# Keys and values of layer 1 projected for all batches ahead of its attention loop, with the router's turned rows and products in buffers of their own

**Profile.** How to read it: one execution, slowest core, us unless ns; L and a number is a source line. 1 busy time by engine, 2 the same in 40 slices (tenths; PEclk the granted TensorE clock), 3 DMA queues, 4 the chain that set the end, 5 groups by cost and what they waited for, 6 DMA issues and landing times.

```text
span 1071.3 us, 21305 instructions
## 1 busy us (share of the span) xinstructions
PE 912.1 (85%) x6168; PEld 782.9 (73%) x6169; DVE 535.7 (50%) x1576; ACT 490.1 (46%) x1216; POOL 341.7 (32%) x592
## 2 busy tenths in 40 slices
PE   3899999999996499999999996598787787739995
PEld 2677787877875399999999995477676676627774
DVE  1677877878775322222222221378656666723332
ACT  1355555655553245444444442245344343326663
POOL 5134444454443111111111111233444434423432
PEclk9999999999999699999999998689898989859998
DMA  4442433423212311011011001122212222032330
GB/s 110 120 111 62 98 108 82 118 75 84 71 46 80 112 43 40 26 39 36 30 39 35 28 19 41 46 68 67 81 50 76 56 71 58 26 105 89 103 101 29
DMA packets 120289, 71.82 MB, mean 67 GB/s; under 512 B 76566, under 2 KB 114063, under 8 KB 120216
## 3 DMA queue, kind: packets, MB, share of 16 engines
q1 hardware_dynamic: 111336, 52.01, 18.9%
q0 software_dynamic: 6816, 16.92, 4.5%
q10 hardware_dynamic: 2064, 2.00, 0.6%
HBM read 48.39 MB, written 24.34 MB: 68 GB/s over the span
## 4 chain that ended last, share of the span: by engine, by line
PE 75%; DVE 8%; issue 6%; ACT 4%; POOL 3%; DMA 1%; ACTq 1%; SPq 1%; POOLq 0%; DVEq 0%
PE ps L1116 16%; PE ps L1127 16%; PE ps L930 6%; PE ps L871 6%; PE ps L903 6%; PE ps L938 4%; PE ps L885 3%; PE ps L914 3%; PE ps L959 3%; PE ps L888 3%; PE ps L986 2%; DVE scratch L1217 2%; DVE scratch L1213 2%; PE ps L974 2%; PE ps L1102 2%
## 5 line engine op out<-in xcount | busy, mean ns | idle before, releaser
L1116 PEld LDWEIGHTS ps<-scratch 128*128 128x128 f32 x1560 | 186.5, 194 | 19.1 <-issue 11.0
L1116 PE MATMUL ps<-scratch 128*128 128x128 f32 x1560 | 192.2, 279 | 6.2 <-ACT scratch L797 5.7
L1127 PE MATMUL ps<-w2sb,scratch 128*128 x780 | 184.6, 383 | 0.5 <-ACT scratch L805 0.5
L805 ACT ACTIVATE scratch<-ps,b1T 128x128 f32<-128x128 f32 x390 | 109.0, 378 | 116.0 <-PE ps L1127 114.1
L1127 PEld LDWEIGHTS ps<-w2sb,scratch 128*128 128x128 f32 x780 | 142.2, 190 | 21.9 <-issue 1.3
L608 POOL DMA_INDIRECT x_between_layers<-scratch,token_i x39 | 38.4, 984 | 264.5 <-DVE scratch L1453 257.8
L1445 DVE TENSOR_SCALAR scratch<-scratch 128x256 f32<-128x256 f32 x78 | 32.9, 422 | 169.0 <-PE ps L1102 158.0
L785 ACT ACTIVATE scratch<-w1sb 128x256 f32 (+1 forms) x117 | 69.6, 625 | 88.5 <-PE ps L1116 70.2
L871 PE MATMUL ps<-scratch,wq 128*128 128x256 f32 x256 | 77.4, 456 | 33.8 <-ACT scratch L634 32.2
L647 ACT ACTIVATE scratch<-scratch 128x616 f32<-128x616 f32 x96 | 68.7, 716 | 78.2 <-DVE scratch L1218 76.2
L523 POOL DMA_INDIRECT slot_rows<-xres,slot_i x64 | 65.6, 1024 | 73.2 <-DVE slot_i L1309 60.4
(11 more groups left out here) (156 smaller groups left out, 1391.5 us busy)
## 6 DMA issues: line engine op xcount, KB each, us to landing
scratch<-slot_rows SPq DMA_DIRECT2D x78, 130.0 KB, 2.1
w1sb<-in_L_ffn_w_dram SPq DMA_DIRECT2D x16, 512.0 KB, 4.1
w2sb<-in_L_ffn_w_dram SPq DMA_DIRECT2D x13, 512.0 KB, 5.2
xres<-in_x_dram SPq DMA_DIRECT2D x16, 256.0 KB, 5.2
xres<-x_between_layers SPq DMA_DIRECT2D x16, 256.0 KB, 3.1
scratch<-in_ctx_dram SPq DMA_DIRECT2D x32, 77.0 KB
v_rows<-scratch SPq DMA_DIRECT2D x32, 77.0 KB
w1sb<-in_L_ffn_W_dram SPq DMA_DIRECT2D x16, 128.0 KB, 2.2
```

The source lines that it names most:

```text
L805: ins = act.activation(f_hT[:, n, :], ps[:, 2 * r + n // 4, (n % 4) * P:(n % 4 + 1) * P], ACT.Gelu, bias=b1T[:, n, bass.ds(e, 1)])
L1116: ins = pe.matmul(ps[:, 2 * r + n // 4, (n % 4) * P:(n % 4 + 1) * P], w1_tile[:, k, n * P:(n + 1) * P], f_xT[:, k, :], start=(k == 0), sto ...
L1127: ins = pe.matmul(ps[:, 6, 0:D], f_hT[:, k, :], flat(w2sb[:, bass.ds(e * KC + k, 1), :]), start=False, stop=(k == KC - 1))
```

**Starting point.**

- median of the timed runs: 1070.3 us (1069.31 to 1071.88)
- the profiled execution: 1073.1 us, span in the trace 1071.3 us
- TensorE busy: 912.1 us, 85% of the span
- VectorE, ScalarE, GpSimd busy: 535.7, 490.1, 341.7 us
- mean granted TensorE clock: 0.93 of full speed
- layer 0 attention, then its FFN: to about 380 us, then to 657 us
- layer 1: ahead of its loop, attention loop, router's end and FFN: from 657 us, from 697 us, from about 938 us
- TensorE in L871 waiting for ScalarE in L634 (700 to 905 us): 31.9 us in 11 waits
- projection of one batch's keys, L885, 790 to 832 us: 0.85 us
- granted clock from 650 to 665, 665 to 680, 680 to 695, 710 to 730 us: 0.89, 0.50, 0.73, 1.00

**Task.**

```python
def _L1_xattn_ref(q, k, v, mask, wq_kernel, wq_bias, wk_kernel, wk_bias, wv_kernel, wv_bias):
    B, S, D, H = (4, 512, 256, 8)
    DEPTH = D // H
    ...
    qp = q @ wq_kernel + wq_bias
    kp = k @ wk_kernel + wk_bias
    vp = v @ wv_kernel + wv_bias
    qh, kh, vh = (_split_heads(qp), _split_heads(kp), _split_heads(vp))
    scores = jnp.einsum('bhsd,bhtd->bhst', qh, kh) * scale
    scores = scores + mask[:, None, :, :] * jnp.asarray(-1000000000.0, scores.dtype)
    attn = jax.nn.softmax(scores, axis=-1)
    out = jnp.einsum('bhst,bhtd->bhsd', attn, vh)
    ...
x = x + jnp.tanh(g_xattn[0]) * _L0_xattn_ref(_layernorm(x, axis=-1), ctx_1024, ...)
x = x + jnp.tanh(g_ffn[0]) * _L0_ffn_ref(_layernorm(x, axis=-1), ...)
x = x + jnp.tanh(g_xattn[1]) * _L1_xattn_ref(_layernorm(x, axis=-1), ctx_1024, ctx_1024, mask_BxSxS2_ff0, ...)
x = x + jnp.tanh(g_ffn[1]) * _L1_ffn_ref(_layernorm(x, axis=-1), ...)
```

**Modification.** In layer 1 the context of all batches is loaded in one transfer at the start of layer 0's FFN, and ahead of the attention loop eight pairs of batches are turned, and their keys and values projected, through banks 4, 5 and 6 in place of 7. ScalarE adds the key bias and keeps all keys in SBUF; VectorE adds the value bias for a pair at a time; values go to a place in DRAM for each batch. In the loop the per-batch turning, projection and readout are gone, and GpSimd makes the masked keys from the stored ones. In both layers the router's turned rows get a buffer of their own (`rT`), its products stand in bank 6 instead of bank 2, and the waits and the order of the steps around it are changed to suit.

```diff
+KT0 = 16 * D
+CT1 = KT0 + NC * NB * Z
+VS1 = CT1 + 2 * NC * 2 * Z
...
-LG0 = GZ
+LG0 = 16 * 17
...
-        v_dram = {L: nc.dram_tensor(f"v_rows{L}", (2, VROWS[L] + VPADS, D // ATT[L]["H"]), F32, kind="Internal").ap() for L in (0, 1)}
+        v_dram = {L: nc.dram_tensor(f"v_rows{L}", (2 if L == 0 else NB, VROWS[L] + VPADS, D // ATT[L]["H"]), F32, kind="Internal").ap() for L in (0, 1)}
...
+        kT_all = w2_flat[:, KT0:CT1].rearrange("p (c n) -> p c n", c=NC)
+        cT_pair = [w2_flat[:, CT1 + q * 4 * Z:CT1 + (q + 1) * 4 * Z].rearrange("p (c n) -> p c n", c=NC) for q in range(2)]
+        v_pair = [w2_flat[0:Z, VS1 + q * 2 * D:VS1 + (q + 1) * 2 * D] for q in range(2)]
...
+                if L == 1 and b >= PAIRS:
+                    sp.wait_ge(A["cT_ps", 1], b - PAIRS + 1)
...
             def store_v(L, b):
-                sp.wait_ge(A["v_evac", L], b + 1)
-                wait(sp, A["v_loaded", L], 16 * V_LOADS[L] * (b - 1))
                 d = D // ATT[L]["H"]
-                sp.dma_start(v_dram[L][b % 2, 0:VROWS[L], :].rearrange("(h z) d -> z h d", z=Z),
-                             vst.rearrange("z (h d) -> z h d", d=d)).then_inc(A["v_stored", L], 16)
+                if L == 0:
+                    sp.wait_ge(A["v_evac", 0], b + 1)
+                    wait(sp, A["v_loaded", 0], 16 * V_LOADS[0] * (b - 1))
+                    slot, src = b % 2, vst
+                else:
+                    sp.wait_ge(A["v_evac", 1], b // 2 + 1)
+                    if b % 2 == 0:
+                        wait(sp, A["v_stored", 1], 16 * b)
+                    slot, src = b, v_pair[b // 2 % 2][:, b % 2 * D:(b % 2 + 1) * D]
+                sp.dma_start(v_dram[L][slot, 0:VROWS[L], :].rearrange("(h z) d -> z h d", z=Z),
+                             src.rearrange("z (h d) -> z h d", d=d)).then_inc(A["v_stored", L], 16)
 
             def load_v(L, b):
-                sp.wait_ge(A["v_stored", L], 16 * (b + 1))
+                sp.wait_ge(A["v_stored", L], 16 * (b + 1) if L == 0 else 32 * (b // 2 + 1))
...
+                    sp.dma_start(xres[0:Z, 2 * PAIRS:NT, 0:D], ctx_in.rearrange("b z d -> z b d")).then_inc(A["ctx_loaded", 1], 16)
...
                     sp.wait_ge(F["y_sb", 0], SLOT_TILES)
-                    load_ctx(1, 0)
+                    load_biases(1)
                     rows_back(sp, 0)
-                    load_batch(1, 0, with_ctx=False)
-                load_biases(L)
-                if L == 0:
-                    sp.wait_ge(zeros_made, 1)
-                    for v, n in ((v_dram[0], 0), (v_dram[1], 1)):
-                        sp.dma_start(v[:, VROWS[n]:VROWS[n] + VPADS, :].rearrange("s r d -> r s d"),
-                                     pad_rows[0:VPADS, 0:2 * (D // ATT[n]["H"])].rearrange("r (s d) -> r s d", s=2)).then_inc(v_padded, 16)
-                for b in range(1, NB + 1):
-                    if b < NB:
-                        load_batch(L, b)
-                    store_v(L, b - 1)
-                    load_v(L, b - 1)
-                    if L == 1:
-                        load_mask(b - 1)
-                    if b == NB - 1:
-                        sp.wait_ge(bias_split, L + 1)
-                    load_weights(L, b - 1)
+                    for b in range(3):
+                        load_batch(1, b, with_ctx=False)
+                    for b in range(NB):
+                        store_v(1, b)
+                        if b == 1:
+                            load_v(1, 0)
+                            load_mask(0)
+                    sp.wait_ge(bias_split, 2)
+                    for b in range(NB):
+                        if b > 0:
+                            load_v(1, b)
+                            load_mask(b)
+                        if b + 3 < NB:
+                            load_batch(1, b + 3, with_ctx=False)
+                        load_weights(1, b)
...
+                def make_kbd(b):
+                    pool.wait_ge(A["kT_sb", 1], b // 2 + 1)
+                    wait(pool, A["s_ps", 1], U * (b - 1))
+                    k = kT_all[:, :, b * Z:(b + 1) * Z]
+                    pool.tensor_tensor(kbd[b % 2][:, :, 0:2 * Z].rearrange("p c (h z) -> p c h z", h=2),
+                                       k.unsqueeze(2).broadcast_to([P, NC, 2, Z]),
+                                       headmask[1][:].unsqueeze(1).unsqueeze(3).broadcast_to([P, NC, 2, Z]), ALU.mult
+                                       ).then_inc(A["kbd_done", 1], 1)
...
                     frame_v()
+                    make_kbd(0)
                     rstd_batch(0)
+                    make_kbd(1)
                     scale_mask(0)
                     rstd_batch(1)
                     build_v(0)
@@ -588,6 +629,9 @@
                     for b in range(NB):
                         if b + 1 < NB:
                             scale_mask(b + 1)
+                        if b + 2 < NB:
+                            make_kbd(b + 2)
+                        if b + 1 < NB:
                             build_v(b + 1)
                         if b > 0:
...
-                    wait(act, R["lg_ps", L], b - 2 if L == 0 else b - 3)
...
                 def rT_evac(k):
                     act.wait_ge(R["xT_ps", L], k + 1)
-                    wait(act, A["q_ps", L], upto(k + (3 if L == 0 else 4), NB))
                     wait(act, R["lg_ps", L], k)
-                    act.activation(xT.rearrange("p a b -> p (a b)"), ps[:, 7, :], ACT.Copy).then_inc(R["xT_sb", L], 1)
-
-                cT_evac(0)
-                x_apply(0)
-                xT_evac(0)
-                q_evac(0)
-                if L == 0:
+                    act.activation(rT.rearrange("p a b -> p (a b)"), ps[:, 7, :], ACT.Copy).then_inc(R["xT_sb", L], 1)
...
+                def cT_pair_evac(p):
+                    act.wait_ge(A["cT_ps", 1], p + 1)
+                    wait(act, A["kv_ps", 1], p - 1)
+                    act.activation(cT_pair[p % 2].rearrange("p a b -> p (a b)"), ps[:, 4, 0:4 * Z], ACT.Copy).then_inc(A["cT_sb", 1], 1)
+
+                def kT_evac(p):
+                    act.wait_ge(A["k_ps", 1], p + 1)
+                    for f in range(NC):
+                        ins = act.activation(kT_all[:, f, 2 * p * Z:2 * (p + 1) * Z], ps[:, 5, f * 2 * Z:(f + 1) * 2 * Z], ACT.Identity,
+                                             bias=bk[:, f:f + 1])
+                    ins.then_inc(A["kT_sb", 1], 1)
...
+                    cT_pair_evac(0)
+                    for p in range(PAIRS):
+                        if p + 1 < PAIRS:
+                            cT_pair_evac(p + 1)
+                        kT_evac(p)
+                        if p == 2:
+                            x_apply(0)
+                        if p == 3:
+                            xT_evac(0)
+                        if p == 4:
+                            q_evac(0)
+                            x_apply(1)
+                        if p == 5:
+                            xT_evac(1)
+                        if p == 6:
+                            exp_unit(0, 0)
+                            q_evac(1)
...
-                    if b < NB - 3:
-                        cT_evac(b + 3)
...
                 def project_q(b):
-                    ctx_turned = 1 if b == 0 else 2 if L == 1 and b == 1 else min(b + 2, NB)
-                    pe.wait_ge(A["cT_sb", L], ctx_turned)
+                    if L == 0:
+                        pe.wait_ge(A["cT_sb", 0], 1 if b == 0 else min(b + 2, NB))
...
+                def turn_ctx_pair(p):
+                    pe.wait_ge(A["ctx_loaded", 1], 16)
+                    wait(pe, A["cT_sb", 1], p)
+                    for c in range(NC):
+                        for q in range(2):
+                            at = (2 * c + q) * Z
+                            ins = pe.transpose(ps[:, 4, at:at + Z], xres[0:Z, 2 * (PAIRS + p) + q, c * P:(c + 1) * P], ident[0:Z, 0:Z])
+                    ins.then_inc(A["cT_ps", 1], 1)
+
+                def project_kv_pair(p):
+                    src = cT_pair[p % 2]
+                    pe.wait_ge(A["cT_sb", 1], p + 1)
+                    wait(pe, A["kT_sb", 1], p)
+                    if p == 0:
+                        pe.wait_ge(const_loaded, consts_there[1])
+                        pe.wait_ge(F["y_sb", 0], SLOT_TILES)
+                    for f in range(NC):
+                        for k in range(NC):
+                            ins = pe.matmul(ps[:, 5, f * 2 * Z:(f + 1) * 2 * Z], wk[:, k, f * P:(f + 1) * P], src[:, k, :],
+                                            start=(k == 0), stop=(k == NC - 1))
+                    ins.then_inc(A["k_ps", 1], 1)
+                    wait(pe, A["v_evac", 1], p)
+                    for q in range(2):
+                        for k in range(NC):
+                            ins = pe.matmul(ps[0:Z, 6, q * D:(q + 1) * D], src[:, k, q * Z:(q + 1) * Z], wv[:, k, :],
+                                            start=(k == 0), stop=(k == NC - 1))
```

(161 more changed lines are left out.)

48 lines of the change are left out of this document (17 added, 31 removed).

**Estimate beforehand.** It took layer 1's attention loop as bound by TensorE's chain past bank 7, waiting for ScalarE, with no engine full. 1070.3 us less 35 (steady batches) and 3 (first two), plus 6 ahead of the loop: 1038 us, range 1027 to 1053 us.

**Outcome.** Change in run time: -2.5%.

The changed kernel took 1043.88 us (median of four runs, 1041.39 to 1047.11) against 1070.69 us beside it: a ratio of 0.9752, with a 95% interval of 0.9722 to 0.9782, or 26.8 us less. In a second set of runs on another occasion it took 1044.42 us against 1075.80 us, a ratio of 0.9717 (0.9694 to 0.974). Between the two profiled executions the span fell by 31.7 us; that is more than the medians differ by, because the profiled execution after, 1041.39 us, is the fastest of its four and the one before, 1073.1 us, lies above all four of the timed ones.

What follows compares the result with a forecast made beforehand.

Steps and rivals of the forecast that it cites:

- a ring of VectorE and GpSimd: Layer 1's attention loop: expert choice, indirect stores, scaled mask and next softmax end last after the change; 13.6 us a batch.
- the late batches: Last batches of layer 1's loop before the change, without key work: period 12.5 us, VectorE waiting 2.98 us for the mask.
- the statistics of the next rows: Work a steady batch adds to the late batches' period: 0.75 us and about 0.4 us of aggregation and gaps.
- should fit in its slack: GpSimd's masked keys in layer 1's loop, behind the mask in its order, were expected to fit in GpSimd's slack.
- Forecast for the turns: Steady batches of layer 1's loop: about eleven, each from 16.8 to 13.6 us, a gain of 35 us.
- The stretch ahead of the loop: Work before layer 1's attention loop: 39.5 us before, estimated at 45 us after, 6 us more.
- The keys and values: All sixteen batches' keys and values, projected ahead of layer 1's loop: about 27.5 us of TensorE.
- the 3 us given to them: First two batches of layer 1's loop: a gain of some 3 us.
- the stretches to which the forecast gave nothing: Among them layer 0, held to be bound by TensorE with unchanged work there: no gain.
- The forecast's way to a slower kernel: Layer 1: batch stays near 16.8 us, stretch ahead grows by over 6 us, giving 1077 us; chance of slower 0.04.

**Why the prediction was right.**

**The main cause.** In layer 1's loop the queries' projection on TensorE waited about 3 us a batch, 31.9 us in 11 waits, for ScalarE to read the turned context out of the PSUM bank that both use; that readout stood behind an exponential that waits for VectorE's softmax. The change takes the context out of the loop, and with it the wait. With all the work left in the loop, and only these two steps of ScalarE exchanged, the kernel took 1048.5 us against 1073.9 us: 25.5 us less, where the whole change gave 26.8 us in one set of runs and 31.4 us in another. The rows of before show the readout ready and held back: the turned context was in the bank at 803.00 us (the end of L862), ScalarE had nothing to do, but the exponential that stood first (L647) waited 3.72 us for VectorE:

```profile
802.68 0.32 PE L862 MATMUL ps<-ident,scratch 77*128 77x77 f32 x2 [0.23 <-ACT scratch L629]
806.25 0.72 ACT L647 ACTIVATE scratch<-scratch 128x616 f32<-128x616 f32 x1 [3.72 <-DVE scratch L1218]
806.88 0.28 ACT L634 ACTIVATE scratch<-ps 128x154 f32<-128x154 f32 x1
807.21 1.13 PE L871 MATMUL ps<-scratch,wq 128*128 128x256 f32 x4 [3.48 <-ACT scratch L634]
```

The wait had a second price, which the forecast did not name. Behind it the projection ran at a lower granted clock: 0.66, 0.72 and 0.50 of full speed over the three projections between 790 and 828 us, where it was 1.00 with the two steps exchanged (790 to 800 us). Ten projections took 30.1 us in the steady loop, and 19.9 us both after the change and with the two steps exchanged.

The 2.0 us a batch of TensorE work that left the loop (turning 0.3, keys and values 0.85 and 0.86) is not what those 25.5 us are, since in that run it stayed. Moving it out is worth some microseconds more: with everything projected ahead and the router's steps as before, the kernel took 1040.9 us in the same set of runs, another 7.5 us less. By the rows, part of that is VectorE's keys and values, about 0.9 us a turn, which left VectorE's part of the ring described next.

The Trainium skill, "PSUM — Partial Sum Buffer", section "Engine vs sequencer instructions", says that the queues of ScalarE, VectorE and GpSimd are strictly first in, first out. The trace agrees: the readout, whose input had been there since 803.00 us, started only at 806.88 us, 0.65 us after the softmax pass had ended at 806.23 us, behind the exponential that had waited for that pass.

**The new pace.** The forecast named a ring of VectorE and GpSimd (the choice of experts, the indirect stores, the scaled mask, the next softmax) and 13.6 us a turn. It was 13.91 us, and TensorE is not in the chain. With the mask put ahead of the stores, and nothing else, the kernel took 0.960 of the time before instead of 0.972 to 0.975, and a turn 12.56 us: the ring was real. The choice is its link to the stores, as forecast: the stores start when VectorE has made the slots. From there to the next softmax a turn takes 3.63 us, where the late batches of before took 3.64 us.

**The 0.3 us a turn that was missing.** The late batches, which had no next rows to prepare, ran at 12.54 us a turn, and 0.75 and 0.4 us for the statistics of the next rows make 13.69 us, which the forecast rounded down to 13.6. Measured, the stretch with the statistics grew by 1.03 us, and the stretch with the first softmax by 0.33 us. The term for the second was zero: GpSimd's masked keys "should fit in its slack". They do fit on GpSimd, and they do not slow the VectorE instruction beside them, but they push the blocks of values (L590) 0.7 us later, into a softmax pass on VectorE. That pass started at 792.38 us and took 1.11 us:

```profile
790.56 0.69 POOL L571 TENSOR_TENSOR scratch<-w2sb,headmask 128x308 f32<-128x308 f32 x1
791.22 1.61 POOL L590 TENSOR_TENSOR w2sb<-scratch,head_of_row 128x384 f32<-128x384 f32 x2
```

From 750 to 862 us every first pass of a turn took 1.10 or 1.11 us and every second one 0.80 us. Before the change the blocks of values ended before that pass began, and the 64 executions of this form of the pass took 800 to 803 ns. The Trainium skill, "SBUF — State Buffer", section "SBUF: two separate sides", says that a VectorE instruction with two inputs in SBUF and a GpSimd instruction that reads SBUF take one pair of ports in turn, and the other waits. The trace agrees: this pass has two inputs in SBUF, and it ended at 793.49 us, 0.66 us after the blocks of values at 792.83 us, about its own 0.80 us. In the kernel with the mask ahead of the stores, the residual does the same: it started at 800.74 us beside the blocks of values, took 1.80 us in place of 0.48 us, and ended 0.29 us after them. No run here took the overlap away alone, so its share in the 0.3 us is read, not shown.

**The sum.** Forecast for the turns: 35 us, counted as 11 turns of 16.8 - 13.6 = 3.2 us. Measured: 32.1 us over ten turns (the stretch between GpSimd's scaled masks number 4 and 14), again 3.2 us each. Here two errors cancelled: a turn before took 17.15 us on average, since four of the ten took 17.4 us or more, and a turn after 13.94 us. The stretch ahead of the loop was put at 45 us and took 40.2 us, 0.7 us more than before instead of 6. The keys and values took 26.7 us of TensorE, as forecast (27.5 us), but they filled time in which TensorE had waited: from 660 to 700 us it was busy 22.6 us before and 32.8 us after. It was also granted more of the higher of its two clock levels, 2.4 GHz (0.91 and 0.94 of full speed from 660 to 700 us, against 0.50 and 0.73 from 665 to 695 us before), so that the two queries' projections there took 3.8 us instead of 7.3 us. How much each of the two is worth is not separated. Against that, the first turns did not gain the 3 us given to them but lost 1.7 us. These errors of +2.9, -5.3 and +4.7 us, and -2.0 us in the stretches to which the forecast gave nothing, leave the 31.7 us of the two traces 0.3 us from the 32 us of the forecast. That is luck, in the terms and in the choice of executions: by the medians the gain was 26.8 us, and 1043.88 us lies 5.9 us above the forecast of 1038 us, inside the range of 1027 to 1053 us.

**The loop's start.** The lost 1.7 us in the first turns were laid to the order of the transfers, since GpSimd waited 18.0 us for the mask of batch 1 and VectorE then 5.7 us for GpSimd. Loading that mask earlier gave 1042.8 us beside 1044.4 us, no more than the spread of the runs: behind the mask, the bias work held TensorE's first turned softmax, and with it the scores. What else keeps the first four turns from the later pace stays open.

**The other side.** The forecast's way to a slower kernel was a clock that falls while TensorE idles beside the ring, or a ring made longer by the masked keys. The granted clock of the steady loop was 0.90 after and 0.88 before, and the ring grew by 0.3 us. Neither came near it.

**The router's part**, for which the forecast gave nothing in layer 0 and no term in layer 1, gives nothing: without it the changed kernel took 1040.9 us, 0.969 of the time before where the whole change took 0.972 and 0.975, and the ten turns took 139.5 us as with it. Put alone into the kernel before it costs 12.6 us: the product with the values then waits for VectorE to read the router's counts from the bank they share (7.9 us in 9 waits), in a chain that still holds the old wait. After the change the same wait hides in the slack that TensorE has.

**What to carry to other kernels.**

When an engine waits for a short readout on another, look at what stands ahead of that readout in the other engine's order before moving any work: exchanging two instructions gave 25.5 us here, and a large rebuild 27 to 33 us. Forecast the pace after by finding turns that already lack the removed work (here the last batches) and adding only what they miss; that came within 0.3 us of 13.9 us. Read such turns by engine and time as well as by the chain of waits, which left out here that the stores waited for the router's choice. The next limit is then named by the same rows, and moving the short step that others wait for (0.62 us of mask) ahead of the long one that nothing in the loop waits for (2.4 us of indirect stores) was worth another 12 to 16 us, until VectorE itself, with instructions stretched by those of GpSimd beside them, became the limit.

**What the runs showed of the hardware.**

- A VectorE pass of 128x616 with both inputs in SBUF took 1.11 us instead of 0.80 us when it started 0.45 us before the end of two GpSimd products of 128x384; the VectorE pass with one input in PSUM beside the masked keys kept its 0.80 us. With more overlap a GpSimd product of 128x308 took 1278 ns instead of 694 ns, and a VectorE residual of 128x256 up to 1802 ns instead of 485 ns.
- A wait can be paid twice on TensorE: with a wait of about 3 us ahead of them, the products of a projection took a median of 634 ns at a granted clock of 0.50 to 0.72, and 379 ns with the wait gone, at 1.00 in the turn looked at.
- The granted clock of TensorE over the loop rose from 0.88 to 0.97 when the wait of about 3 us in each turn went and the work stayed. With the work gone too it was 0.90; that trace has TensorE idle at another point, up to 2.3 us a turn ahead of the product with the values.
- Two indirect stores of 128 rows hold GpSimd for 1.10 and 0.96 us with 0.3 us between them; all of it lay in the path of the step behind them.
